# The front of a conv-attention-MoE block as one chunk pipeline

## The diff under test

The prologue goes. First statistics (`stats0`, `scale0`), first scaling (`apply0`, now ScalarE) and first transposes (`turn1`) are pieces of the pipeline, two or three chunks ahead. The second scaling (`apply2`) moves to ScalarE too. `out_b` is split into three fp16 parts, summed into one row with weights by product (`project`), not added by GpSimd; the row sum is halved later with the rest. Gate products (two taps at a time, or one or three) alternate with the QKV products, which run a step later than before for the last part; V comes two tiles to a bank. The pipeline is unrolled, without hardware loops. Constants are loaded in two groups, taps first.

```diff
-        def pipeline(fori, *pieces):
...
+        def pipeline(*pieces):
+            for c in range(-3, CHUNKS + 3):
                 for work, lag in pieces:
...
+                    if 0 <= c + lag < CHUNKS:
+                        work(c + lag, (c + lag) % 2)
...
-                    pool.tensor_tensor(UB[:, ds((2 * i + b) * TPC, TPC), :], us[:, b],
-                                       rows[:, 0].unsqueeze(1).broadcast_to([P, TPC, D]), ALU.add)\
...
+            def deviation0(c, b):
+                act.wait_ge(s["var0"], c + 1)
+                ge(act, s["rs0"], 2 * (c - 1))
+                act.activation(sm0[:, 1, b], sm0[:, 0, b], ACT.Sqrt).then_inc(s["sd0"], 1)
+            def apply0(c, b):
+                act.wait_ge(s["rs0"], 2 * (c + 1))
+                for t in range(TPC):
+                    act.activation(us[:, c * TPC + t], X[:, c * TPC + t], ACT.Identity, bias=sm0[:, 3, b, t:t + 1],
+                                   scale=sm0[:, 2, b, t:t + 1]).then_inc(s["us_done"], 1)
...
+            def apply2(c, b):
+                act.wait_ge(s["x1"], TPC * c + TPC)
+                act.wait_ge(s["a4"], 2 * (c + 1))
+                ge(act, s["u2_st"], 16 * c)
+                ge(act, s["tr2"], DH * c)
+                for t in range(TPC):
+                    act.activation(u2[:, t], x1[:, t], ACT.Identity, bias=sm[:, 8, t:t + 1],
+                                   scale=sm[:, 7, t:t + 1]).then_inc(s["u2"], 1)
...
-            pipeline(act.Fori, (tanhs, 0), (turned, -2), (high, -2), (v_out, -2), (squares, -1), (normed, -1),
-                     (deviation, -1))
+            pipeline((tanh_gate(1), -1), (high(3), -3), (deviation2, -2), (v_out(0), -3), (apply2, -2), (v_out(1), -3),
+                     (lifted, 2), (turned, -2), (squares, -1), (deviation0, 3), (deviation1, -1), (high(0), -2),
+                     (normed, -1), (high(1), -2), (apply0, 3), (setup, 2), (high(2), -2), (tanh_gate(0), 0), (tanh_cand, 0))
...
+            def stats0(c, b):
+                dve.wait_ge(x_loaded[b], 16 * (c // 2 + 1))
+                ge(dve, s["mv0"], TPC * (c - 1))
+                for t in range(TPC):
+                    dve.bn_stats(st0[:, b, t], X[:, c * TPC + t]).then_inc(s["st0"], 1)
...
+                for t in range(TPC):
+                    dve.bn_aggr(mv0[:, b, t], st0[:, b, t]).then_inc(s["mv0"], 1)
...
+            def bias_rows(c, b):
...
+                dve.wait_ge(queued["consts"], CONSTS)
+                dve.tensor_scalar(ob16[:, 0], ob[:, :], OB_SCALE, None, ALU.mult).then_inc(s["ob_part"], 1)
...
-            pipeline(dve.Fori, (scan, 0), (residue(0), -2), (taps_of(0, 1), 1), (residue(1), -2), (taps_of(2), 1),
-                     (residue(2), -2), (taps_of(3), 1), (residue(3), -2), (branch, -1), (taps_of(4), 1), (moments, -1),
-                     (variance, -1), (taps_of(5), 1), (scale, -1), (taps_of(6), 1), (moments2, -1), (norm2, -1))
+            pipeline((moments2, -2), (scan, -1), (residue(3), -3), (scale2, -2), (taps_of(0, 1, 2), 0), (stats0, 3),
+                     (branch, -1), (moments, -1), (variance, -1), (taps_of(3), 0), (scale, -1), (residue(0), -2),
+                     (taps_of(4), 0), (residue(1), -2), (scale0, 3), (diagonals, 2), (bias_rows, 1), (taps_of(5), 0),
+                     (residue(2), -2), (taps_of(6), 0))
...
+            def turn1(c, b):
+                ge(pe, s["u2T"], DH * (c - 4))
+                ge(pe, s["ut_done"], DH * c)
+                for mm in transposes(c, lambda t, h: us[:, c * TPC + t, h * P:(h + 1) * P], s["us_done"]):
+                    mm.then_inc(s["tr1"], 1)
...
+            def gate_taps(first, last):
+                def work(c, b):
...
+                    for n in range(first, last):
+                        h, k = divmod(n, TAPS)
+                        if k == 0:
+                            ge(pe, s["tanh_g"], DH * (c - 1) + (h + 1))
+                        mm = pe.matmul(G[h][:, :], diag[:, h, k], uT[:, h, c * CHUNK + k:(c + 1) * CHUNK + k],
                                        start=(k == 0), stop=(k == TAPS - 1))
...
+            def project(c, b):
...
+                        pe.matmul(out, twos[:, :], ob_sum[:, :], start=True, stop=False)
...
-            pipeline(pe.Fori, (stage1, 0), (stage2b, -2), (stage3, -2), (stage2, -1))
+            pipeline((gate_taps(0, 1), 0), (qk(3), -3), (gate_taps(1, 3), 0), (values(0), -3), (gate_taps(3, 5), 0),
+                     (turn1, 2), (values(1), -3), (gate_taps(5, 7), 0), (project, -1), (turn2, -2),
+                     (gate_taps(7, 9), 0), (qk(0), -2), (gate_taps(9, 11), 0), (qk(1), -2), (gate_taps(11, 13), 0),
+                     (qk(2), -2), (gate_taps(13, 14), 0))
```

More of the change, by code:

```diff
@@ L44 @@
 QK_SCALE = 64.0
+OB_PARTS = 3
+OB_SCALE = 8.0
 ds = bass.ds
@@ L122, in front_phase @@
         wqkv = m.sb("wqkv", [P, DH, 3 * D])
-        rows = m.sb("rows", [P, 2, D])
+        ob = m.sb("ob", [OB_PARTS, D])
+        ob16 = m.sb("ob16", [OB_PARTS, OB_PARTS, D], F16)
+        ob_sum = m.sb("ob_sum", [OB_PARTS, D], F16)
+        twos = m.sb("twos", [OB_PARTS, P], F16)
+        norm = m.sb("norm", [P, D])
         tanh_g = m.sb("tanh_g", [P, 2, DH, CHUNK])
@@ L153, in front_phase @@
         block = body.enter_context(nc.Block(no_gpsimd_drain=True))
-        consts = [(taps[:, 0], gate_w.rearrange("(h p) o k -> p h (o k)", p=P)),
-                  (taps[:, 1], cand_w.rearrange("(h p) o k -> p h (o k)", p=P)),
-                  (bias[:, 0], gate_b),
+        tap_loads = [(taps[:, 0], gate_w.rearrange("(h p) o k -> p h (o k)", p=P)),
+                     (taps[:, 1], cand_w.rearrange("(h p) o k -> p h (o k)", p=P))]
+        consts = [(bias[:, 0], gate_b),
                   (bias[:, 1], cand_b),
                   (decay[:, 0], log_decay),
+                  (ob[:, :], out_b.partition_broadcast(OB_PARTS)),
                   (wout[:, :, :], out_wT.rearrange("(h p) e -> p h e", p=P)),
[L160 to L163, removed]
-        def pipeline(fori, *pieces):
-            def step(c, b):
-                for work, lag in pieces:
[L170 to L180, removed]
+                  (norm[:, :], norm_w.partition_broadcast(P)),
+                  (wqkv[:, :, :], w_qkv.rearrange("(h p) e -> p h e", p=P))]
+        TAP_LOADS, CONSTS = 16 * len(tap_loads), 16 * len(consts)
+        def pipeline(*pieces):
+            for c in range(-3, CHUNKS + 3):
+                for work, lag in pieces:
+                    if 0 <= c + lag < CHUNKS:
+                        work(c + lag, (c + lag) % 2)
         @block.sync
@@ L216, in _ @@
                                pattern=[[-1, P]], channel_multiplier=1).then_inc(s["ident1"], 1)
+            for dst, src in consts:
+                pool.dma_start(dst, src).then_inc(queued["consts"], 16)
             pool.memset(vt[:, :, :, HD:HD + 1], 1.0).then_inc(s["vt"], 1)
[L219 to L222, removed]
-                    pool.tensor_tensor(UB[:, ds((2 * i + b) * TPC, TPC), :], us[:, b],
-                                       rows[:, 0].unsqueeze(1).broadcast_to([P, TPC, D]), ALU.add)\
-                        .then_inc(s["ub_done"], 1)
@@ L227, in _ @@
         @block.scalar
         def _(act):
[L229 to L239, removed]
@@ L240, in _, with setup @@
-            act.wait_ge(s["exp_done"], 2)
-            def tanhs(c, b):
-                for h in range(DH):
-                    act.wait_ge(s["tap"], (c + 1) * DH * TAPS)
-                    ge(act, s["gated"], DH * (c - 1))
+            def setup(c, b):
+                if c == 1:
+                    act.wait_ge(queued["consts"], CONSTS)
+                    act.activation(decay[:, 1], decay[:, 0], ACT.Exp).then_inc(s["exp_done"], 1)
+                    act.mul(bias[:, 0], bias[:, 0], 0.5).then_inc(s["exp_done"], 1)
+                    act.wait_ge(s["exp_done"], 2)
@@ L247, in tanhs, with lifted, tanh_cand @@
+            def lifted(c, b):
+                for h in range(DH):
+                    act.wait_ge(s["tr1"], DH * c + (h + 1))
+                    act.copy(uT[:, h, c * CHUNK + PAD:(c + 1) * CHUNK + PAD], T[h][:, :]).then_inc(s["ut_done"], 1)
+            def tanh_cand(c, b):
+                act.wait_ge(s["tap"], (c + 1) * DH * TAPS)
+                ge(act, s["gated"], DH * (c - 1))
+                for h in range(DH):
                     act.activation(tanh_c[:, b, h], cand[:, h], ACT.Tanh, bias=bias[:, 1, h:h + 1])\
@@ L248, in tanhs, with tanh_gate @@
                        .then_inc(s["tanh_c"], 1)
-                for h in range(DH):
+            def tanh_gate(h):
+                def work(c, b):
                     act.wait_ge(s["gate_conv"], c * DH + (h + 1))
@@ L253, in tanhs @@
                        .then_inc(s["tanh_g"], 1)
+                return work
             def squares(c, b):
@@ L280, in turned, with high, work @@
             def turned(c, b):
+                ge(act, s["v"], 2 * c)
                 for h in range(DH):
```

(115 more changed lines are left out.)

133 lines of the change are left out of this document (50 added, 83 removed).

## What the kernel has to compute

```python
u  = layernorm(x)                                     # x: 4096 x 256
gate = sigmoid(conv7(u, gate_w) + gate_b)             # depthwise, along the sequence
cand = tanh(conv7(u, cand_w) + cand_b)
h  = decay_scan(gate * cand, exp(log_decay))          # h[t] = decay * h[t-1] + gated[t]
y  = h @ out_w.T + out_b + u
r  = y * rsqrt(mean(y * y) + RMS_EPS) * norm_w
x1 = x + layernorm(r)
u2 = layernorm(x1)
q, k, v = split(u2 @ w_qkv)
...  # causal attention, w_o, layernorm, top-2 of 8 experts, layernorm
return x1 + layernorm(...)
```

## Where the time went without the edit

| | |
|---|---|
| median of 3 runs | 2548.63 us |
| profiled execution | 2549.45 us (span 2547.7 us) |
| busy over the span: TensorE, VectorE, ScalarE, GpSimd | 84%, 74%, 58%, 25% |
| busy in 143.7 to 184.8 us (one chunk) | TensorE 34.29, VectorE 28.23, ScalarE 17.04 us |
| last store of the front issued; first work of attention | 364.95; 370.93 us |

### Its profile

One profiled execution on the slowest core, in us unless ns is written; L12 is line 12 of the kernel. 1 busy time (PEld: TensorE's weight loads), 2 busy tenths in 40 slices (PEclk: granted clock), 3 DMA queues, 4 the chain that ended last, 5 costly groups with the idle time before them and its releaser, 6 DMA issues. The chain is left out here.

```text
span 2547.7 us, 51110 instructions
## 1 busy us (share of the span) xinstructions
PE 2148.2 (84%) x19173; PEld 963.6 (38%) x19174; DVE 1892.8 (74%) x2516; ACT 1468.7 (58%) x2047; POOL 644.2 (25%) x753
## 2 busy tenths in 40 slices
PE   3888756899999999999999999999886599999920
PEld 2444421222222222222222222222343599989810
DVE  7776524788889989999999999998775444444465
ACT  1344322567677777777777777888664233333344
POOL 4000012115535234232220000000045233333222
PEclk9899876889999999999999999999987799999965
DMA  2022234342433412411130000002144511111161
GB/s 87 17 84 84 79 90 78 56 102 93 133 105 105 100 62 88 115 64 62 50 79 29 29 17 28 2 29 70 53 171 134 221 50 50 46 48 48 39 215 66
DMA packets 104045, 195.89 MB, mean 77 GB/s; under 512 B 11892, under 2 KB 71796, under 8 KB 101680
## 3 DMA queue, kind: packets, MB, share of 16 engines
q1 hardware_dynamic: 79392, 99.50, 14.5%
q0 software_dynamic: 24464, 93.78, 10.7%
HBM read 91.48 MB, written 101.44 MB: 76 GB/s over the span
## 5 line engine op out<-in xcount | busy, mean ns | idle before, releaser
L1046 ACT ACTIVATE raw<-a_R 128x1024 f32<-128x1024 f32 (+3 forms) x1152 | 1089.7, 953 | 401.6 <-PE a_R L1301 374.4
L1109 DVE TENSOR_REDUCE a_mx<-a_R 128x2 f32<-128x1024 f32 (+1 forms) x1024 | 1188.0, 1204 | 147.7 <-PE a_R L1317 59.3
L1346 PE MATMUL a_O<-raw 128*17 128x256 f32 (+4 forms) x8960 | 697.0, 384 | 26.7 <-ACT raw L1046 17.9
L1317 PE MATMUL a_R<-raw,a_Q 48*128 48x512 f16 (+3 forms) x2304 | 438.1, 377 | 89.4 <-DVE a_mx L1109 25.7
L1301 PE MATMUL a_R<-a_Q,raw 49*128 49x512 f16 (+3 forms) x2304 | 440.6, 379 | 23.1 <-DVE a_mx L1109 15.9
L950 POOL TENSOR_SCALAR_AFFINE_SELECT raw<-raw 128x256 f32<-128x256 f32 x256 | 103.9, 406 | 1034.5 <-ACT raw L1046 1032.6
L1301 PEld LDWEIGHTS a_R<-a_Q,raw 49*128 49x128 f16 x2304 | 111.5, 93 | 495.0 <-issue 240.8
L1535 ACT ACTIVATE e_g<-e_H,k_tri 128x256 f32<-128x256 f32 x312 | 130.5, 470 | 264.6 <-PE e_H L1587 264.6
L1346 PEld LDWEIGHTS a_O<-raw 128*17 128x17 f32 x8960 | 152.1, 96 | 290.6 <-issue 227.8
L1317 PEld LDWEIGHTS a_R<-raw,a_Q 48*128 48x128 f16 x2304 | 111.9, 94 | 281.7 <-ACT raw L1046 160.7
L1587 PE MATMUL e_H<-e_xT,raw 128*128 128x256 f16 x1872 | 211.7, 273 | 0.0
(11 more groups left out here) (222 smaller groups left out, 1683.4 us busy)
## 6 DMA issues: line engine op xcount, KB each, us to landing
places_d<-k_h POOLq DMA_DIRECT2D x45, 780.0 KB, 6.8
k_h<-in_w POOLq DMA_DIRECT2D x16, 1024.0 KB, 6.2
wt_d<-a_parts POOLq DMA_DIRECT2D x16, 1024.0 KB, 4.5
raw<-wt_d SPq DMA_DIRECT2D x16, 1024.0 KB, 15.4
e_x<-places_d SPq DMA_DIRECT2D x39, 260.0 KB, 2.8
qk_d<-f_parts SPq DMA_DIRECT2D x8, 1024.0 KB, 5.4
a_Q<-qk_d SPq DMA_DIRECT2D x48, 128.0 KB, 5.0
raw<-qk_d SPq DMA_DIRECT2D x48, 128.0 KB, 9.6
```

Of the source, the lines that this page charges most:

```text
L1046: act.activation(Pt[:, n % P_SLOTS, :, c0:], R[:, 2 * slot:2 * slot + 2, c0:], ACT.Exp, scale=HD ** -0.5 / (QK_SCALE * QK_SCALE)).then_inc ...
L1109: dve.tensor_reduce(row.rearrange("p (b a t) -> p b a t", b=2, a=2)[:, :, pr, t], R[:, 2 * slot:2 * slot + 2, 0:width], AX.X, ALU.max).the ...
L1317: mm = pe.matmul(R[:, 2 * slot + b, at:at + width], queries(q)[rows, pair, t * P:(t + 1) * P], Kt[rows, pair, kk * CHUNK:kk * CHUNK + widt ...
L1346: mm = pe.matmul(O[h * VW:h * VW + HD + 1, cols], V[:, kk * TPC + j, g * GROUP + h, :], Pt[:, (2 * step + h // 2) % P_SLOTS, h % 2, cols], ...
```

## On the chip

Faster: a run takes 2.9% less time than it did.

The changed kernel takes 2474.34 us (2472.27 to 2477.4, four runs), the kernel before, timed beside it, 2548.18 us: a ratio of 0.971, 95% interval 0.9696 to 0.9724. That is 73.8 us less.

A forecast was written before the change was run, and what follows sets the result against it. The prediction took the front to be bound by in-order engines waiting for each other, TensorE next. Its terms summed to 315 us until attention, 56 us earlier than 370.9, with everything behind shifting along: 2493 us, range 2473 to 2515.

The forecast's parts named there:

- The front is bound by in-order engines waiting for each other, with TensorE next: First 370.9 us, up to attention: no engine is full; engines waiting for each other set the time, TensorE being next.
- Everything behind should shift as a block: From the start of attention on: the change acts only on the first 370.9 us, and the rest just moves earlier.
- A middle chunk takes 41.1 us with TensorE busy 34.3: Middle of the front before the change: granted clock 0.92, VectorE busy 28.2 us; basis for a step of 34 instead of 41.
- The first gate product at about 26 us: Start of the front: the first gate product comes at about 26 us, not 60, as the separate prologue is removed.
- The sum gave 315 us for the front: Front: 26 us, light steps 17 and 24, one 31, three 34, two 32, drain 45, 6 to attention; 56 us earlier.
- The two light steps: Front, just behind the first gate product: two steps of 17 and 24 us.
- The gate products fill the gaps, and denser work should hold the clock: Full chunks: gate products fill gaps where QKV products wait for evictions, giving a step of 34 us instead of 41.
- A drain of 45 us and 6 to attention: End of the front: drain shorter than the present tail; its chain through projection, two norms, transposes and QKV remains.
- The scalings moved to ScalarE: Both scalings leave VectorE for ScalarE at about 0.59 us a tile, 4.7 us a chunk, which fits beside its 17.
- The bias as a product: Full chunk on TensorE: 2 us added for transposes and bias products, within an estimated 33 us of work.
- The strongest way to the other side: Front: engines wait in a ring, step about 45 us, front ends near 385, kernel about 2563 us; chance of slower 0.04.

## Afterwards

### Why the prediction held, and which of its terms were off

The front, up to the start of attention, got 77.7 us shorter. The main cause: TensorE, which takes its work in the order of its queue, stands idle less, waiting for VectorE and ScalarE: 43.5 us instead of 104.2, and these 60.7 us are most of the gain. 40.3 of the 77.7 us are gained before the first gate product, 3.1 in the next three chunks, 13.8 in the four full steps (a step runs from one chunk's first gate product to the next chunk's) and 20.5 in the tail (from the last chunk's first gate product to attention). Three parts of the new order stand behind this:

- The first norm is overlapped with the rest. With it run ahead of everything again the kernel took 2490.3 us instead of 2474.3, and the front ended 18.9 us later. Even so the first gate product came at 43.95 us, 12.7 us earlier than before; the reason for these 12.7 us was not taken apart.
- Gate products, which wait for no link of the chain of norms, are put between the QKV products and the projection. With a chunk's gate products back in one block, and the orders of VectorE and ScalarE fitted to it, the kernel took 2528.0 us and the front ended 46.5 us later. Of these, 32.0 us are idle time of TensorE (75.5 against 43.5) and 14.5 busy time, at a granted clock of 0.85 to 0.96 from the first gate product on, against 0.95 to 0.99. But 31.1 of the 46.5 us arise in the first three chunks, mostly because that kernel waits twice 9.6 us for a scan, which the kernel before did not. What compares is the four full steps: they took 17.5 us longer with the block, 4.5 of them again for the scan, and the change gained 13.8 there.
- A chunk's projection stands ahead of the QKV products of the chunk before it. Before, TensorE did the projections of the last two chunks and then stood 10.5 us each time for the norms behind them; now QKV products fill that time. This accounts for the tail as far as the traces show; no run put it back. Alternation and overlap are not what shortened it: in all seven variants of the changed kernel that were run, whichever of the two they undid, the tail took 77.8 to 80.5 us, 80.4 in the changed kernel, and 100.8 before.

The 18.9 and the 46.5 us do not add up to a share of the gain, since the second holds waits of its own. The unrolling of the loops was not undone either; before, the gate products, with which a pass of TensorE's loop begins, waited 0.8 us in the whole front. The Trainium skill's page "Perfetto Trace Analysis", section "Optimization Strategy", says that where the most-contended engine changes over time, interleaving those regimes may help. This case agrees: before the first gate product VectorE was the busiest engine (40.4 of 56.7 us), behind it TensorE, and overlapping the two was worth 18.9 us of the front.

- "The front is bound by in-order engines waiting for each other, with TensorE next": right. TensorE was idle 104.2 of 370.9 us before and 43.5 of 293.2 after.
- "Everything behind should shift as a block": right for the changed kernel, 2176.8 us before and 2177.0 after. It was not so for every variant: with the scalings on VectorE attention's score products spanned 1434.6 us instead of 1424.8 with the same text.
- "A middle chunk takes 41.1 us with TensorE busy 34.3": this step failed. That stretch is not a chunk. The gate blocks of chunks 3 to 7 start 35.2 us apart, so the stretch holds 1.17 chunks, and a chunk's TensorE work was 34.3 / 1.17 = 29.3 us. From the wrong unit came 33 us of TensorE work and a step of 34; measured were 29.4 us busy in a step of 31.6, at a granted clock of 1.00, and 25.2 us of VectorE where 30 were estimated. The gain per step was promised as 7 us and was 3.5. That the time was missed by little is luck in part: the sum adds up the new steps and never subtracts from the wrong 41 us.
- "The first gate product at about 26 us": it came at 16.34 us. A chunk of the first norm takes 4.6 us (its transposes start at 8.24 and 12.87 us), and only two chunks are needed. This is the largest mis-sized term, 9.7 us.
- The sum gave 315 us for the front, and it is 293.2: 9.7 us from the first gate product, 2.5 from the step predicted as 31 (28.5), 5.6 from the three of 34 (96.4 in all), 4.9 from the two of 32 (59.1 in all), and 0.8 back in drain and hand-over (51 predicted, 51.8). The two light steps were 41 predicted and 41.1 measured. Nearly all misses have the same sign, so the kernel came out at 2474 us and not 2493, at the lower edge of the range of 2473 to 2515; two of its four runs, 2472.27 and 2472.89 us, lie below that edge.
- "The gate products fill the gaps, and denser work should hold the clock": right in the full steps, where TensorE's idle time fell from 19.0 to 8.4 us and the granted clock rose from 0.94 to 0.99. It is not the larger part of the gain: the full steps hold 13.8 of the 77.7 us.
- A drain of 45 us and 6 to attention, "shorter than the present tail since its chain remains": the size was right, 47.4 us from the last gate product to the last matmul's end and 4.4 to attention. The base was not: the stretch of 52 us that the prediction calls the tail is only a part of the old drain, which took 88.6 us measured the same way. So the prediction did not see that the drain held 36.8 of the 77.7 us.
- The scalings moved to ScalarE: it holds them (19.2 us busy in 31.6), as said, but nothing came of VectorE's relief. With them back on VectorE the front ended at 292.4 us instead of 293.2; the kernel took 2483.0 us, and what it took more lies in attention.
- The bias as a product: 32 products on a busy TensorE against a wait of VectorE for GpSimd. With GpSimd adding again the kernel took 2477.4 us, within the spread of the runs: no gain and no loss that can be measured.
- The strongest way to the other side, a ring of waits that makes a step 45 us: it did not come in this change, but it is real. With the gate products in one block and the rest as in the changed kernel the kernel took 2547.8 us and a full step 42.8 us on average; with the block in another place, and VectorE's last residue first in its step, 2576.0 us and 44.6, slower than before the change. In both an engine stood over 13 us a step behind a wait, with work behind it that was ready.

### What to carry to other kernels

Work that waits for nobody is best used as filler: cut it into pieces of about the length of the waits (here 1.7 us for two taps, against waits of 0.2 to 2.4 us in a step; other lengths were not tried) and put one between the links of a chain, on the engine that runs both. At the end of a pipeline, where such work is spent, the head of the last chunk's chain can stand ahead of the products of the chunk before it, as the traces, though no run of its own, suggest. Then check the orders of the other engines against it, because a long block on one in-order engine holds a second engine's queue, and through it a third. And measure a stage's period from the starts of the same instruction in successive chunks before dividing busy time by it.

### What was not expected of the hardware

- GpSimd's add of two SBUF operands (2.67 us) holds up a VectorE product of two SBUF operands beside it: two of these took 3.45 us instead of 1.28. The time of the kernel, 2477.4 us against 2474.3, does not show it beyond the spread of the runs.
- The order of TensorE's queue alone was worth 73 us of 2474, and that of TensorE's queue together with one piece of VectorE's 102 us, with the same instructions on every engine.
- Behind an unchanged front time (292.4 against 293.2 us) the same text of attention took 10 us more in one program than in another. No run here says why.
